# A graph network on one core: all dense tiles of layer 2 in one stage, with reshaped products, norms and relu

## The chip, the cores and the metric

The kernel runs on one core of a Trainium2 chip. The metric is the device time of one execution in microseconds (us). The work is in float32 throughout. The engines are TensorE (PE in the rows, its weight loads PEld), VectorE (DVE), ScalarE (ACT), GpSimd (POOL) and SyncE (SP), each with its own instruction stream; they meet through semaphores. TensorE's granted clock is given as a share of 2.4 GHz, and its two levels here are 1.0 (2.4 GHz) and 0.5 (1.2 GHz).

## The reference, cut to what matters

```python
def sage_conv(x, src, dst, Wl, Wr, b):
    agg = segment_sum(x[src], dst) / clip(deg, 1.0)[:, None]
    return agg @ Wl.T + x @ Wr.T + b

# 100000 nodes, 25000 edges; widths 64 -> 128 -> 128 -> 64
h = relu(batchnorm(sage_conv(x, ..., Wl0, Wr0, b0), g0, be0))
res = h
h = relu(batchnorm(sage_conv(h, ..., Wl1, Wr1, b1), g1, be1)) + res
u = sage_conv(h, ..., Wl2, Wr2, b2)
x = layernorm(x + u)
x = layernorm(x + relational_conv(x, ..., edge_type_32))
```

Most nodes have no edge that ends in them. For those rows the aggregate is zero and every layer is plain arithmetic on the row itself: two products with a relu each, a residual, a third product, and the two layer norms. These are the **dense rows**: 196 tiles of 512 nodes. The rows of the edges (25000 sources and as many targets, in 49 groups of 512) are computed beside them and written over them later.

## The kernel before, in words

The program is a chain of stages with a barrier between two of them. Each stage is a `with ExitStack()` block with its own tiles and semaphores. Two of them matter here, with a short look at others for the prices of operations.

**The layer-2 stage** (L1909 to L2173) goes over the 49 edge groups. For group g: GpSimd gathers four 128x128 blocks of `agg1` (L2002) with indices that SyncE has loaded from `slot_home` into `idx` (L1945). TensorE transposes them (L2013), forms the second-layer product of the sources from `h0` and the transposed aggregate (L2023, L2024), then the third-layer products of sources (L2039) and targets (L2030). It sums messages over runs of equal targets (`GroupSums.add`, L277, ten products, and `carry`, L284, four). ScalarE makes the copies and relus (L2078, L2082, L2086). VectorE makes the selection matrices (L262, L264), the residuals (L2123, L2127), the copies and sums (L2132 to L2145) and the means (L297). SyncE loads `h0`, `xe`, `h0t`, `h1t`, `xt` and the broadcast row `run_dst_tile` for later groups into rings of two buffers, and stores `ue`, `ut` and `agg_out`. Between these steps, in an order written out by hand in each engine's `group`, stand two dense tiles per edge group (`PER = 2`), so this stage does 98 of the 196 dense tiles.

**The dense stage** (L2176 to L2317) does the other 98 dense tiles, two per edge group, and the edge rows of the last layer: GpSimd copies two index columns into `idx` (L2219), gathers four blocks of `agg2` (L2223) and scatters four blocks of `x1` (L2231); VectorE adds, takes the moments with `bn_stats` and `bn_aggr`, and normalizes (L2281 to L2300, the parts 0 to 3 of `rows`). Rings here have four buffers.

**One dense tile** is the class `DenseRows` (L1683). TensorE: `first` (L1753, L1754) multiplies a 128x256 tile `xT`, which holds two halves of 64 features, by `W0_top` and `W0_bot`, 128-row weights of which 64 rows are zero. `second` (L1761) is one product of 512 columns. `third` (L1771, L1775) has two products of 256 columns with `U_x` and four of 128 with `U_h`. ScalarE: `relu0` (L1801), `relu1` (L1807), for each of the two norms four Squares of 128x64 with an accumulator (L1813), and two roots (L1821). It also issues the load of the next `xT` (L1722). VectorE: the `residual` (L1862), `first_norm` (a reciprocal L1868, four operations L1871 that read PSUM) and `second_norm` (L1878, L1882). The order in which an engine takes the steps of neighbouring tiles is that of the methods `tensor`, `scalar` and `vector`. In `tensor`, `third` of tile d waits until `first_norm` of tile d-2 has read the bank that it writes, and until the `residual` of tile d is there.

The 64-row products that the relations stage already uses (L2385) and the `tensor_reduce` of earlier stages are outside the change.

Of the kernel before, what the change touches and what calls it, by code (L numbers as in the profile page):

```python
# [300 lines left out]
def gnn_program(nc, x, src, dst, edge_type_32, Wl0, Wr0, b0, Wl1, Wr1, b1, Wl2, Wr2, b2,  # L301
# [181 lines left out]
    with persistent:  # L483
# [1197 lines left out]
        PER = 2  # L1681

        class DenseRows:  # L1683
# [4 lines left out]
            def __init__(self, makers, first, groups, h1_bank=None):  # L1688
                sb, psum, sem, ring = makers
                self.SLOTS = groups * PER  # L1690
                self.first_tile, self.n = first, PER * E_GROUPS
# [6 lines left out]
                self.o = sb("o", [P, 4, J, OUT])  # L1698
                small = sb("small", [P, 6, 4, J])
                self.sum1, self.std1, self.r1, self.sum2, self.std2, self.r2 = (small[:, i] for i in range(6))  # L1700
                self.pH0 = psum("dH0")
                self.pH1 = psum("dH1") if h1_bank is None else h1_bank
                self.pU = psum("pU", 2)
                self.loaded, self.stored = ring("d_loaded", self.SLOTS), ring("d_stored", 4)
                self.first_done, self.h0_ready, self.second_done, self.relu_done = (
                    sem(f"d_{n}") for n in ("first", "h0", "second", "relu"))
                self.h2_ready, self.u_done, self.y_done, self.o_done = (sem(f"d_{n}") for n in ("h2", "u", "y", "o"))

                self.n1, self.n2 = ([sem(f"d_{n}{k}") for n in ("square", "root", "recip")]
# [5 lines left out]
            def rows_of(self, d):  # L1715

                return TAIL_P if isinstance(d, int) and d + self.first_tile == D_GROUPS else P


            def load(self, eng, d, slot):  # L1720
                w = 2 * self.rows_of(d)
                eng.dma_start(self.xT[:, slot, 0:w], at(xT_dense, d + self.first_tile)[:, 0:w])\  # L1722
                    .then_inc(self.loaded[slot], 16)
# [12 lines left out]
            def store(self, eng, d, slot):  # L1736
                p = self.rows_of(d)
                eng.wait_ge(self.o_done, d + 1)
                eng.dma_start(at(out_dense, d + self.first_tile) if p == P else out_tail,
# [9 lines left out]
            def first(self, eng, d, slot, turn):  # L1749
                w = 2 * self.rows_of(d)  # L1750
                eng.wait_ge(self.loaded[slot], 16 * turn + 16)
                eng.wait_ge(self.h0_ready, d + 1)
                eng.matmul(self.pH0[:, 0:w], W0_top[:], self.xT[:, slot, 0:w], start=True, stop=True)  # L1753
                eng.matmul(self.pH0[:, w:2 * w], W0_bot[:], self.xT[:, slot, 0:w], start=True, stop=True)\  # L1754
                    .then_inc(self.first_done, 1)

            def second(self, eng, d, slot):
                w = 4 * self.rows_of(d)
                eng.wait_ge(self.h0_ready, d + 2)
                eng.wait_ge(self.relu_done, d + 1)  # L1760
# [24 lines left out]
            def tensor(self, eng, d, slot, turn, bank_read=None):  # L1785
# [3 lines left out]
                if bank_read:  # L1789
                    bank_read()  # L1790
# [873 lines left out]
```

## Time and profile before

| what | value |
|---|---|
| device time, three runs | 3547.43, 3548.95, 3551.23 us (median 3548.95) |
| the profiled execution | 3547.14 us, span of its instructions 3545.4 us |
| mean granted TensorE clock | 0.847 |
| busy: TensorE, VectorE, ScalarE, GpSimd | 2901.2, 2065.9, 1314.0, 1711.9 us (82, 58, 37, 48%) |
| DMA | 475.35 MB, mean 134 GB/s over the span |

The profiled execution's own time is 1.7 us over its span and 1.8 us below the median of the runs. The span has about ten stages, and the busy shares are means over stages with different limits; a stage must be read by its own stretch of time. In the table of slices the span is cut into 40 parts of 88.6 us. Matmuls are listed as records, two for each float32 product; a line that groups records gives their first start and the time up to their last end.

### The profile page before, as it was taken

The numbers are of one execution on the slowest core, as the hardware profiler recorded it, in microseconds if no ns is written. First come the engines' busy times: TensorE is split into PE (matmuls) and PEld (weight loads), VectorE is DVE, ScalarE is ACT, GpSimd is POOL, SyncE is SP. The second block draws the span as 40 slices with busy tenths as digits, with TensorE's granted clock in tenths as the row PEclk, the third lists the DMA queues.
The fourth block names the chain that finished last, engine by engine and source line by source line (L and its number), as shares of the span: only waits on it lengthen the run. The fifth ranks groups of instructions, "written<-read, shape, count | busy, mean of one in ns | idle before, by whom it ended". The sixth has DMA issues, their size and how long they took to land. (4 is left out here: it accounts for less than half of the span.)

```text
span 3545.4 us, 64808 instructions
## 1 busy us (share of the span) xinstructions
PE 2901.2 (82%) x15473; PEld 2311.8 (65%) x15473; DVE 2065.9 (58%) x6859; ACT 1314.0 (37%) x5067; POOL 1711.9 (48%) x1890
## 2 busy tenths in 40 slices
PE   3885399899999989969999999887777756777675
PEld 1784398767777754438888888665555534666665
DVE  3567744456666633336666666566655621777776
ACT  0000000045555544426666666576666611000000
POOL 2774376533333300012223223277777766677777
PEclk9998677799999999979999999998999955555555
DMA  4773255578878856655666666544444434223222
GB/s 147 208 212 96 62 135 132 124 167 186 186 184 186 185 155 192 193 146 154 183 174 173 180 182 170 132 80 80 82 78 81 72 106 123 71 69 75 73 72 58
DMA packets 581716, 475.35 MB, mean 134 GB/s; under 512 B 249409, under 2 KB 475849, under 8 KB 580707
## 3 DMA queue, kind: packets, MB, share of 16 engines
q1 hardware_dynamic: 494289, 383.92, 35.8%
q0 software_dynamic: 53824, 60.41, 15.7%
q10 hardware_dynamic: 33552, 30.46, 3.0%
q8 instruction: 16, 0.26, 0.0%
q14 instruction: 35, 0.29, 0.0%
HBM read 305.66 MB, written 170.09 MB: 134 GB/s over the span
## 5 line engine op out<-in xcount | busy, mean ns | idle before, releaser
L2002 POOL DMA_INDIRECT layer_A<-agg,layer_idx x196 | 196.2, 1001 | 802.0 <-DMA layer_idx<-slot_home 755.3
L1334 POOL DMA_INDIRECT layer_Z<-agg,layer_idx x196 | 187.0, 954 | 343.0 <-DMA layer_Z<-x_src 291.5
L277 PE MATMUL final_run_sums<-final_M,final_run_R 128*128 128x64 f32 x980 | 220.6, 422 | 144.5 <-DMA final_M<-msg_by_rel,final_idx 140.7
L277 PEld LDWEIGHTS final_run_sums<-final_M,final_run_R 128*128 128x128 f32 x980 | 212.8, 331 | 157.3 <-issue 154.5
L1474 DVE BATCH_NORM_STATS2 statD<-layer_pH 128x512 f32 (+1 forms) x196 | 136.7, 697 | 191.5 <-PE layer_pH L1363 191.4
L2223 POOL DMA_INDIRECT dense_A<-agg,dense_idx x196 | 201.0, 1026 | 91.1 <-issue 49.3
L1771 PE MATMUL dense_pU<-U_x,dense_xT 128*128 128x256 f32 x392 | 136.9, 434 | 122.1 <-DVE dense_dh L1862 122.1
L1122 POOL DMA_INDIRECT agg_Z<-in_x,agg_idx x196 | 191.0, 975 | 86.1 <-issue 46.5
L2492 POOL DMA_INDIRECT out<-final_o,final_idx x196 | 198.3, 1012 | 71.1 <-issue 58.8
L2483 POOL DMA_INDIRECT final_M<-msg_by_rel,final_idx x196 | 199.4, 1017 | 68.2 <-issue 45.7
L816 POOL DMA_INDIRECT lookup_xg<-in_x,lookup_idx x196 | 194.6, 993 | 60.8 <-issue 58.4
L2231 POOL DMA_INDIRECT x_by_rel<-dense_x,dense_idx x196 | 193.1, 985 | 63.1 <-issue 59.1
L1363 PE MATMUL layer_pH<-layer_h0d,Wr1T 128*128 128x512 f32 x392 | 199.7, 591 | 0.5 <-DVE statD L1474 0.4
L277 PE MATMUL agg_run_sums<-agg_xs,agg_run_R 128*128 128x65 f32 x980 | 151.8, 324 | 18.7 <-DVE agg_run_Q L264 14.8
L277 PEld LDWEIGHTS agg_run_sums<-agg_xs,agg_run_R 128*128 128x128 f32 x980 | 148.9, 241 | 22.6 <-DVE agg_run_Q L264 13.0
L1771 PEld LDWEIGHTS dense_pU<-U_x,dense_xT 128*128 128x128 f32 x392 | 69.5, 209 | 142.5 <-DVE dense_dh L1862 139.7
L1425 ACT ACTIVATE layer_h0d<-layer_pH,bn 128x512 f32<-128x512 f32 x196 | 151.1, 771 | 26.7 <-PE layer_pH L1357 26.1
L1775 PEld LDWEIGHTS dense_pU<-U_h,dense_dh 128*128 128x128 f32 (+1 forms) x784 | 134.7, 215 | 15.1 <-issue 0.9
L1626 DVE COPY bn_h<-bn_pH 128x512 f32<-128x512 f32 x49 | 33.9, 692 | 185.4 <-PE bn_pH L1578 185.4
L219 ACT ACTIVATE layer_agg_out<-layer_run_kept,weight_col 128x128 f32<-128x128 f32 x196 | 78.7, 401 | 164.9 <-DVE layer_run_kept L214 162.4
L860 PE MATMUL lookup_pTab<-lookup_rise,lookup_reached 98*128 98x129 f32 x784 | 103.2, 286 | 44.6 <-DVE lookup_tile_of L939 35.0
L1775 PE MATMUL dense_pU<-U_h,dense_dh 128*128 128x128 f32 (+1 forms) x784 | 134.8, 300 | 0.0
(380 smaller groups left out, 8127.9 us busy)
## 6 DMA issues: line engine op xcount, KB each, us to landing
layer_run_dst_tile<-dst_flat SPq DMA_DIRECT2D x98, 256.0 KB
h_dst<-bn_h SPq DMA_DIRECT2D x98, 256.0 KB
lookup_xd<-in_x SPq DMA_DIRECT2D x195, 128.0 KB
layer_xd<-in_x SPq DMA_DIRECT2D x195, 128.0 KB
xT_dense<-layer_xT SPq DMA_DIRECT2D x195, 128.0 KB
agg_run_dst_tile<-dst_flat SPq DMA_DIRECT2D x49, 256.0 KB
h_src<-layer_h0e SPq DMA_DIRECT2D x49, 256.0 KB
agg<-layer_agg_out SPq DMA_DIRECT2D x49, 256.0 KB
```

The source lines that it names most:

```text
L277: eng.matmul(self.place(slot, j), self.R[:, slot, self.FIRST[i] + j - i, :], message(i), start=j == 0 and i == 0, stop=False)
L816: eng.indirect_dma_start(xg[:, slot, j * IN:(j + 1) * IN], None, x, bass.IndirectOffsetOnAxis(ap=idx[:, slot, j:j + 1], axis=0))\
L1122: eng.indirect_dma_start(Z[:, slot, j, 0:IN], None, x, bass.IndirectOffsetOnAxis(ap=idx[:, slot, j:j + 1], axis=0))\
L1334: eng.indirect_dma_start(Z[:, slot, j, IN:P], None, agg0, bass.IndirectOffsetOnAxis(ap=idx[:, slot, j:j + 1], axis=0))\
L1363: eng.matmul(pH1[:, 0:w], Wr1T[:], h0d[:, slot % 2, 0:w], start=True, stop=True).then_inc(d_h1, 1)
L1771: eng.matmul(bank[:, h * 256:(h + 1) * 256], self.xT[:, slot, h * p:(h + 1) * p], U_x[:], start=True, stop=False)
L1775: ins = eng.matmul(bank[:, q * P:(q + 1) * P], self.h2[:, slot % 2, (2 * k + h) * p:(2 * k + h + 1) * p], U_h[:], start=False, stop=k == 1)
L2002: eng.indirect_dma_start(A[:, slot, j, :], None, agg1, bass.IndirectOffsetOnAxis(ap=idx[:, slot, j:j + 1], axis=0))\
L2223: eng.indirect_dma_start(A[:, slot, j, :], None, agg2, bass.IndirectOffsetOnAxis(ap=idx[:, slot, 0, j:j + 1], axis=0))\
L2231: eng.indirect_dma_start(x1_by_rel, bass.IndirectOffsetOnAxis(ap=idx[:, slot, 1, j:j + 1], axis=0), x1[:, slot, j, :], None).then_inc(scat ...
L2483: eng.indirect_dma_start(M[:, slot, j, :], None, msg_by_rel, bass.IndirectOffsetOnAxis(ap=idx[:, slot, 0, j:j + 1], axis=0))\
L2492: eng.indirect_dma_start(out, bass.IndirectOffsetOnAxis(ap=idx[:, slot, 1, j:j + 1], axis=0), o[:, slot, j, :], None, bounds_check=N_NODES ...
```

## The change

All 196 dense tiles move into the dense stage (`PER = 4`), the layer-2 stage keeps only the edge groups. The dense tile is reshaped:

- `first` uses two 64-row products, one on each half of `xT`, into two banks; the `U_x` part of `third` becomes four 64-row products of 128 columns. `pH0` and `pH1` have two banks each, `pU` four.
- The shift of `relu1` is folded into an added shift of `xT` on ScalarE (`shift_rows`, 128x256), its scale into the weights `Wr1s`; `relu1` becomes the maximum in the residual, one `scalar_tensor_tensor` of 128x512 that reads PSUM.
- Each norm has one Square of 128x256 on ScalarE and one `tensor_reduce` on VectorE in place of four Squares with accumulators.
- Gathers and scatters take their indices directly from `slot_idx` and `rel_pos`, in GpSimd loops that are unrolled over all 49 groups; the small index copies and loads go.
- The edge rings of the layer-2 stage have four buffers in place of two, and `run_sums` two banks.

```diff
-        PER = 2
+        PER = 4
...
-                eng.matmul(self.pH0[:, 0:w], W0_top[:], self.xT[:, slot, 0:w], start=True, stop=True)
-                eng.matmul(self.pH0[:, w:2 * w], W0_bot[:], self.xT[:, slot, 0:w], start=True, stop=True)\
-                    .then_inc(self.first_done, 1)
+                for k, W in enumerate((W0_top, W0_bot)):
+                    half = slice(k * IN, (k + 1) * IN)
+                    eng.matmul(self.pH0[:, k, 0:w], W[half], self.xT[half, slot, 0:w], start=True, stop=True)\
+                        .then_inc(self.first_done, 1)
...
+            def third_x(self, eng, d, slot):
+                p = self.rows_of(d)
+                eng.wait_ge(self.y_done, d + 1)
+                for h in range(2):
+                    for k in range(2):
+                        half = slice(k * IN, (k + 1) * IN)
+                        eng.matmul(self.place(d, slot, h, k), self.xT[half, slot, h * p:(h + 1) * p],
+                                   U_x[half, k * P:(k + 1) * P], start=h == 0, stop=False)
+            def third_h(self, eng, d, slot):
+                eng.wait_ge(self.h2_ready, d + 3)
...
+            def tensor(self, eng, d, slot):
+                self.third_x(eng, d, slot)
+                if self.exists(d + 2):
+                    self.first(eng, d + 2, (slot + 2) % self.SLOTS)
+                if self.exists(d + 1):
+                    self.second(eng, d + 1, slot + 1)
+                self.third_h(eng, d, slot)
...
+                eng.activation(self.xT[:, slot, 0:w], self.xT[:, slot, 0:w], ACT.Identity, bias=self.shift[:, 0:1])\
+                    .then_inc(self.shifted, 1)
...
             def residual(self, eng, d, slot):
                 w = 4 * self.rows_of(d)
-                eng.wait_ge(self.relu_done, d + 2)
-                h2 = self.h2[:, slot % 2, 0:w]
-                eng.tensor_tensor(h2, h2, self.h0[:, slot % 4, 0:w], ALU.add).then_inc(self.h2_ready, 1)
+                eng.wait_ge(self.second_done, d + 1)
+                eng.scalar_tensor_tensor(self.h2[:, slot % 2, 0:w], self.pH1[:, slot % 2, 0:w], self.shift[:, 2:3],
+                                         self.h0[:, slot % 4, 0:w], ALU.max, ALU.add).then_inc(self.h2_ready, 1)
+            def sum_squares(self, eng, d, slot, norm, junk, sums):
+                p = self.rows_of(d)
+                eng.wait_ge(norm[0], d + 1)
+                eng.tensor_reduce(sums[0:p, slot % 4], junk[0:p, slot % 2], AX.X, ALU.add).then_inc(norm[1], 1)
...
             def vector(self, eng, d, slot, turn):
                 if self.exists(d - 1):
-                    self.first_norm(eng, d - 1, slot + 3)
+                    self.sum_squares(eng, d - 1, slot + 3, self.n1, self.sq1, self.sum1)
                 if self.exists(d + 1):
                     self.residual(eng, d + 1, slot + 1)
+                if self.exists(d - 2):
+                    self.sum_squares(eng, d - 2, slot + 2, self.n2, self.sq2, self.sum2)
+                if self.exists(d - 1):
+                    self.first_norm(eng, d - 1, slot + 3)
                 if self.exists(d - 3):
                     self.second_norm(eng, d - 3, (slot - 3) % self.SLOTS, turn - 1 if slot < 3 else turn)
...
                     rows(g, slot, turn, 0)
                     rows(g, slot, turn, 1)
+                    dense.vector(eng, PER * g, PER * slot, turn)
                     rows(g, slot, turn, 2)
-                    dense.vector(eng, PER * g, PER * slot, turn)
                     dense.vector(eng, PER * g + 1, PER * slot + 1, turn)
+                    dense.vector(eng, PER * g + 2, PER * slot + 2, turn)
                     rows(g, slot, turn, 3)
+                    dense.vector(eng, PER * g + 3, PER * slot + 3, turn)
...
-                    eng.wait_ge(i_loaded[slot], 16 * turn + 16)
+                    slot = h % RING
+                    if h >= RING:
+                        eng.wait_ge(s_A, h - RING + 1)
...
-                                               bass.IndirectOffsetOnAxis(ap=idx[:, slot, j:j + 1], axis=0))\
+                                               bass.IndirectOffsetOnAxis(ap=slot_idx[:, t:t + 1], axis=0))\
...
                     if more:
                         turn_rows(g + 1, s1, t1)
                     eng.wait_ge(c_O, g + 2)
-                    runs.add(eng, g, slot, lambda i: msg[:, slot, i, :])
-                    eng.wait_ge(c_relu, g + 2)
-                    dense.tensor(eng, PER * g, PER * slot, turn)
+                    runs.add(eng, g, slot % 2, lambda i: msg[:, slot % 2, i, :])
                     if more:
                         second(g + 1, s1, t1)
-                    runs.carry(eng, g, slot)
-                    dense.tensor(eng, PER * g + 1, PER * slot + 1, turn,
-                                 (lambda: eng.wait_ge(c_relu, g + 3)) if more else None)
+                    runs.carry(eng, g, slot % 2)
                     if more:
+                        third_t(g + 1, s1)
                         third(g + 1, s1)
-                        third_t(g + 1, s1)
...
+                    if not isinstance(g, int) or 0 < g < E_GROUPS - 3:
+                        eng.wait_ge(s_u, g)
+                        load_e(g + 3, (slot + 3) % RING)
+                        eng.wait_ge(s_ut, g)
+                        load_t(g + 3, (slot + 3) % RING)
                     if not isinstance(g, int) or g + 2 < E_GROUPS:
                         eng.wait_ge(runs.selected, (J + 1) * g + J + 1)
-                        runs.load(eng, g + 2, slot)
+                        runs.load(eng, g + 2, two)
```

In the diff the pieces are, in order: the class `DenseRows`, VectorE's order in the dense stage, the gather in the layer-2 stage, TensorE's order in that stage, and SyncE's, where the loads now stand ahead of the row of targets. ScalarE's order for tile d becomes: the load of an `xT`, the Square of norm 1 of d-1, the Square of norm 2 of d-2, `shift_rows` of d+3, root 1 of d-1, `relu0` of d+2, root 2 of d-2.

At the start of the dense stage a short chain of small operations on VectorE and TensorE (`fold`, `twice`, `shift`, `Wr1s`) makes the folded weights and shifts, and the first `shift_rows` wait for it.

## Rows read from the trace of the kernel before

**Rows 1.** The page: granted TensorE clock in 40 equal slices, in tenths

```profile
PEclk9998677799999999979999999998999955555555
```

**Rows 2.** Windows: span, busy us per engine (instructions), granted clock, DMA share, GB/s

```profile
90.00:300.00 210.00, 175.38 (x1452) 166.96 (x1451) 124.58 (x366) 8.43 (x41) 159.09 (x166) 0.99 0.79 209
405.00:690.00 285.00, 260.92 (x1739) 256.27 (x1738) 125.88 (x437) 0.00 (x0) 199.86 (x243) 0.77 0.58 134
1646.70:2226.00 579.30, 579.30 (x3615) 479.40 (x3614) 392.96 (x1230) 379.67 (x1765) 164.54 (x164) 1.00 0.66 177
2350.00:2800.00 450.00, 333.15 (x1417) 244.97 (x1417) 272.33 (x1222) 292.07 (x1609) 329.31 (x393) 0.92 0.45 81
```

**Rows 3.** Timeline: start us, duration us, engine, line; first work of three stages

```profile
1562.84 1.76 SPq L1722 DMA_DIRECT2D layer_xT<-xT_dense  x4
...
2286.57 0.18 POOL L2219 COPY dense_idx<-slot_idx 128x4 int32<-128x4 int32 x1 [41.23 <-POOLq L111]
...
2857.03 0.35 SPq L2338 DMA_DIRECT2D relations_idx<-weight_home  x1
```

**Rows 4.** Groups of TensorE instructions, 1646.7 to 2226 us: count | busy us, mean ns

```profile
L2013 PE MATMUL layer_pA<-ident,layer_A 128*128 128x128 f32 x164 | 24.9, 274 | 0.0
```

**Rows 5.** Source L2219: index copies on GpSimd, duration ns min/median/max, first and last start

```profile
L2219 POOL COPY dense_idx<-slot_idx x49: 183/197/672, 2286.6 to 2828.2; 128x4 int32 x40, 128x4 int32<-128x4 int32 x9
```

**Rows 6.** Groups of GpSimd instructions, 2350 to 2806 us: busy us, mean ns | idle before

```profile
L2223 POOL DMA_INDIRECT dense_A<-agg,dense_idx x159 | 163.6, 1029 | 73.1 <-issue 39.7 <-POOL dense_idx L2219 33.4
L2231 POOL DMA_INDIRECT x_by_rel<-dense_x,dense_idx x160 | 157.2, 983 | 48.7 <-issue 48.7
```

**Rows 7.** Timeline, TensorE, part of one group in the layer-2 stage

```profile
1986.83 1.06 PE L2039 MATMUL layer_pO<-W_msg,layer_h 128*128 128x128 f32 x8
...
1989.06 2.42 PE L277 MATMUL layer_run_sums<-layer_msg,layer_run_R 128*128 128x64 f32 x20
1991.32 1.08 PE L1761 MATMUL layer_pH<-layer_dh,Wr1T 128*128 128x512 f32 x2
1992.23 0.59 PE L1753 MATMUL layer_dH<-layer_xT,W_top 128*128 128x256 f32 x2
...
1993.09 0.59 PE L1771 MATMUL layer_pU<-U_x,layer_xT 128*128 128x256 f32 x2
...
1994.85 1.02 PE L2023 MATMUL layer_pH<-layer_h,Wr1T 128*128 128x512 f32 x2
```

**Rows 8.** Timeline, VectorE in the dense stage, and the TensorE wait behind it

```profile
2508.70 0.86 DVE L1871 SCALAR_TENSOR_TENSOR dense_y<-dense_pU,dense_small,biasC_row 128x64 f32<-128x64 f32 x4
...
2509.48 0.68 DVE L1862 TENSOR_TENSOR dense_dh<-dense_dh 128x512 f32<-128x512 f32 x1
...
2510.08 0.17 DVE L1878 RECIPROCAL dense_small<-dense_small 128x4 f32<-128x4 f32 x1
...
2510.22 0.70 PE L1771 MATMUL dense_pU<-U_x,dense_xT 128*128 128x256 f32 x2 [1.65 <-DVE dense_dh L1862]
...
2510.28 0.42 DVE L1882 TENSOR_TENSOR dense_o<-dense_y,dense_small 128x256 f32<-128x256 f32 x1
```

**Rows 9.** Groups by form: count | busy us, mean ns of one | idle before

```profile
L1801 ACT ACTIVATE dense_dh<-dense_dH,bn 128x512 f32<-128x512 f32 x97 | 75.3, 776 | 10.9 <-PE dense_dH L1754 10.9
...
L935 DVE SCALAR_TENSOR_TENSOR lookup_match<-lookup_pTab,src_col,lookup_number 128x128 f32<-128x128 f32 x196 | 54.6, 338 | 2.2 <-PE lookup_pTab L860 2.2
...
L2406 ACT ACTIVATE relations_xrT<-relations_pT 128x256 f32<-128x256 f32 x57 | 21.8, 383 | 131.3 <-PE relations_pT L2375 131.3
...
L442 DVE TENSOR_REDUCE order_n_falls<-order_falls 98x1 f32<-98x256 f32 x1 | 0.4, 420 | 0.0
```

**Rows 10.** Timeline, TensorE at a granted clock of 0.5: 128-row and 64-row products

```profile
597.73 4.53 PE L277 MATMUL agg_run_sums<-agg_xs,agg_run_R 128*128 128x65 f32 x20 [0.52 <-DVE agg_run_Q L264]
...
2901.66 1.12 PE L2385 MATMUL relations_pM<-relations_W,relations_xrT 64*128 64x64 f32 x8 [0.88 <-DMA relations_W<-rel_weights,relations_idx]
2902.71 0.69 PE L2375 MATMUL relations_pT<-ident,relations_xr 128*128 128x128 f32 x2
```

More of the change, by code:

```diff
@@ L1782, in start_tensor @@
-                self.first(eng, 1, 1, 0)
-                self.second(eng, 0, 0)
-            def tensor(self, eng, d, slot, turn, bank_read=None):
-                if bank_read and self.exists(d + 2):
-                    self.first(eng, d + 2, *later(slot, turn, 2, self.SLOTS))
-                if bank_read:
-                    bank_read()
+                eng.wait_ge(self.s_fold, 1)
+                eng.matmul(self.pU[:, 0, 0:P], ones[:], self.fold[:], start=True, stop=True).then_inc(self.s_rows, 1)
@@ L1810, in squares, with shift_rows @@
-            def squares(self, eng, d, slot, norm, rows, junk, sums):
-                p = self.rows_of(d)
-                for q in range(J):
-                    ins = eng.activation(junk[0:p, slot % 2, q, :], rows[:, q, :], ACT.Square,
-                                         accum_out=sums[0:p, slot % 4, q:q + 1])
-                ins.then_inc(norm[0], 1)
+                self.third_h(eng, d, slot)
+            def shift_rows(self, eng, d, slot, turn):
+                w = 2 * self.rows_of(d)
+                eng.wait_ge(self.loaded[slot], 16 * turn + 16)
+                eng.activation(self.xT[:, slot, 0:w], self.xT[:, slot, 0:w], ACT.Identity, bias=self.shift[:, 0:1])\
+                    .then_inc(self.shifted, 1)
@@ L1969, in group @@
-                    if not isinstance(g, int) or g + 3 < E_GROUPS:
-                        load_e(g + 3, (slot + 1) % 2)
-                        load_t(g + 3, (slot + 1) % 2)
-                    dense.stores(eng, g, slot)
-                dense.start_sync(eng)
-                for h in range(2):
-                    load_idx(h, h)
+                        store_u(g + 1, 1 - two)
+                for h in range(RING):
                     load_e(h, h)
                     load_t(h, h)
-                    runs.load(eng, h, h)
@@ L1979, in _ @@
-                eng.wait_ge(s_A, 1)
-                load_idx(2, 0)
+                    if h < 2:
+                        runs.load(eng, h, h)
                 store_u(0, 0)
-                load_e(2, 0)
-                load_t(2, 0)
-                group(0, 0, 0)
-                group(1, 1, 0)
-                loop_from(eng, 2, E_GROUPS - 3, 2, group)
-                for g in range(E_GROUPS - 3, E_GROUPS):
-                    group(g, g % 2, g // 2)
-                dense.finish_sync(eng)
+                for g in range(RING):
+                    group(g, g, 0)
@@ L1990, in _ @@
+                loop_from(eng, RING, E_GROUPS - 5, RING, group)
+                for g in range(E_GROUPS - 5, E_GROUPS):
+                    group(g, g % RING, g // RING)
                 for slot in range(2):
@@ L2160, in group @@
+                    runs.keep(eng, g, two)
+                    eng.wait_ge(agg_stored[two], 16 * (2 * turn + slot // 2) + 16)
+                    runs.means(eng, two, agg_out[:, two, :].rearrange("p (j f) -> p j f", j=J), weight_col, g)
                     if more:
```

300 lines of the change are left out of this document (143 added, 157 removed).

## The prediction

> **What bounds the kernel now.** I read the slices first, then windows over single stages, then timelines inside them. The slices show a full TensorE clock for most of the layer-2 and dense stages and half clock in everything behind them [rows 1]. The first work of three stages gives their lengths: layer 2 723.7 us (1562.84 to 2286.57), dense 570.5 us (to 2857.03), together 1294.2 us [rows 3]. Only these two stages change.
>
> In the layer-2 stage TensorE is busy for 579.30 of 579.30 us at clock 1.00, with DMA at a share of 0.66 [rows 2]. The 164 transposes in that stretch are 41 groups [rows 4], so a group takes 14.13 us; 49 groups take 692 us, and 31 us lie around them. This stage is bound by TensorE.
>
> In the dense stage TensorE is busy for 74%, ScalarE for 65%, VectorE for 61% [rows 2]. The index copies start 541.6 us apart from first to last over 48 steps, 11.28 us per group [rows 5]. GpSimd issues eight indirect DMAs per group of about 1.0 us with 0.3 us between, and idles 33.4 us in 40 groups on its own index copies [rows 6]: 8 x 1.3 + 0.8 is the period. So the stage is bound by GpSimd, and the 49 groups leave 18 us around them. TensorE has time to spare there, and still must wait up to 1.65 us for a residual [rows 8].
>
> **The layer-2 stage after.** A tile costs TensorE 1.77 us for `first` and `second` (1991.32 to 1993.09) and 1.76 for `third` (to 1994.85) [rows 7], 3.53 in all. Two fewer leave 14.13 - 7.06 = 7.07 us of TensorE per group. Three limits now lie close together:
> - TensorE: 7.07 us at full clock.
> - The chain through one group: `add` 2.26 us (1989.06 to 1991.32), two products of 512 columns 0.91 + 1.08, then relu 0.78, residual 0.68, third product 1.06, copy 0.42, five hand-overs of 0.06 [rows 7 to 9]. That makes 7.5 us. The carry and the target product fit beside relu and residual. The selections (about 2 us of VectorE) are behind the previous group's sums and beside `add`.
> - DMA: 177 GB/s x 14.13 us is 2.50 MB per group; two dense loads and two stores of 131 KB each, 0.52 MB, go, 1.98 MB stay. At the rate of the fastest long stretch, 209 GB/s, that is 9.5 us; at 177/0.66 = 268 GB/s, a share of one, 7.4 us [rows 2]. SyncE now issues five loads ahead of the row of targets, but two groups before its use; four buffers cover the rest.
>
> The bounds are 7.5 and 9.5 us. I take 8.4, near the middle, because no long window shows a mean share over 0.79, while the deeper rings keep more transfers waiting. The 31 us around the groups stay (two more groups loaded at the start, but no wait for an index load). 49 x 8.4 + 31 = **443 us**. The index loads and GpSimd's waits for them cost nothing now, since TensorE covers them, and give nothing. GpSimd's 5.2 us for four gathers lie under 8.4.
>
> **The dense stage after.** First the engines alone, per tile. GpSimd: no copies, 8 x 1.3 = 10.4 us per group of four tiles, 2.6. ScalarE: relu 0.78, three passes of 128x256 between 0.38 (a copy from PSUM) and 0.5, two roots of 0.3, a load issue of 0.3: about 3.0; `relu1` and eight Squares go, `shift_rows` comes [rows 9]. VectorE: two reductions of 0.34 (0.42 less the overlap of 0.08 that consecutive operations show), residual 0.63, the norms 0.98 and 0.62, and a quarter of the edge rows. Those are 272.33 us over 40 groups, 6.8, less 2 x 2.2 for tiles, so 2.4 per group [rows 2, 8]. Sum 2 x 0.34 + 0.63 + 0.98 + 0.62 + 0.6 = 3.5. TensorE: 3.53, less what pairs save. None of them gives the period; the order of steps does.
>
> In `tensor`, `third_x` of tile d waits for the first norm of d-2, and now stands **ahead** of `first` and `second`. `second` of d+1 feeds the residual of d+1. In `vector` the first norm of d-1 stands **behind** that residual and behind a reduction. The next `third_x` waits for this norm. So each tile goes once through TensorE and VectorE in series:
> - hand-over 0.06 [rows 8];
> - `third_x` and `first`, twelve records of 64 rows. Unpaired they would be 0.88 + 0.86 = 1.74 us. At half clock eight 64-row records take 1.12 us (0.140 each) where twenty 128-row ones take 4.53 (0.227 each) [rows 10]: a ratio of 0.62 with the fill of the run, and 0.5 if overlap is whole. Bounds 0.87 and 1.08, taken 0.97 as the run here is longer;
> - `second` to its end 1.08, hand-over 0.05;
> - residual from PSUM. An STT of 128 columns takes 0.338, a tensor_tensor of 512 takes 0.68, and 0.60 to the next start [rows 8, 9]; I take 0.63;
> - the reduction, 0.34 (98x256 takes 0.42 [rows 9]);
> - reciprocal and four STT to their end, 0.20 + 0.86 [rows 8].
>
> Sum 4.19 us. The second norm (0.62), the other reduction (0.34) and 1.2 us of edge rows fit beside TensorE's 2.1 us; parts 0 and 1 of the edge rows come in one gap and overrun it, about 0.4 per group, 0.10 per tile. The clock in this stage was 0.92 at a similar load [rows 2]; TensorE's 2.1 us at 0.92 give 0.18 more. Period 4.47 us. 196 x 4.47 = 876. Around it 18 us as before, 4 for the chain that makes weights and shifts (eight hand-overs with small operations, bounds 2 and 6), 4 for one more tile of filling and draining: **902 us**.
>
> ScalarE's chain (Square of d-1, reduction, root) has a whole tile of slack. The unrolled GpSimd loops have no row of their own; bounds are no cost and 0.3 us per DMA, which 17.9 - 10.4 us of slack cover.
>
> **Sum.** 443 + 902 = 1345 against 1294.2: 51 us more. 3547.1 + 51 = 3598; the median of the runs lies 1.8 above the profiled execution, so **3600 us**.
>
> A rule of the Trainium skill speaks against the change as well. Here the relations stage goes from eight 64-row records to a transpose, and that one starts at 2902.71, before the modelled end 2902.78 of the products, so the row shows no pause [rows 10]. The page "TensorEngine Tiling (Array Packing)", section "Key Properties", says that changing the tiling mode drains TensorE. By the row the sum stays as it is; by the rule it would be that of the third case below.
>
> **The cases.**
> 1. Forecast, the serial chain at about 4.5 us and a group of 8.4: 3600 us. Chance 0.38.
> 2. Faster: TensorE's clock stays full and it is TensorE's chain, not DMA, that times the edge groups. Then 7.5 us per group (399 us), pairs overlap wholly and edge rows are hidden: 4.19 - 0.10 = 4.09 per tile (828 us). 1227 us, 68 less: 3481. For it: clock 1.00 in the layer-2 stage. Against it: 0.92 in the dense stage, and DMA has never run at the share that it needs. It decides at a tile of 4.31 us if a group takes 8.0. Chance 0.27.
> 3. Each change between 64 and 128 rows empties the array: the tail of a product, 1.08 - 0.91 = 0.17, twice per tile, 0.34 x 196 = 67 more: 3667. Chance 0.11.
> 4. The change doesn't do what it says: products in pairs follow each other. 0.77 more per tile: 151 more, 3751. Rows 10 speak against it, at half clock and with 64 columns only. Chance 0.12.
> 5. The clock falls more often, as in the stage from 405 to 690 us, where short products with gaps got 0.77 [rows 2]. TensorE's 2.1 us become 2.73, 4.92 per tile, 990 us, and a group 9.5, 497 us: 193 more than before, 3740. Chance 0.12.
>
> **The numbers.** A measurement of this kernel can tell about 0.2% (7 us) from no change. Cases 1 and 3 to 5 are slower, case 2 faster; 0.03 of each side of the border lies within 7 us. Faster 0.24, same 0.06, slower 0.70. The range goes from case 2's time to case 5's: 3485 to 3740, with a tenth left out on either side. The forecast's own range is 3550 to 3650.
>
> **What would show it.** Right: the dense stage lasts about 900 us with TensorE waiting once per tile at `third_x` for the first norm, and VectorE at the residual for `second`; GpSimd has slack there; the layer-2 stage lasts about 440 us with a DMA share over 0.75. The pairs: `third_x` and `first` start 0.9 to 1.1 us before `second`. Wrong: a tile under 4.2 us, a wait of `third_x` that is absent, or a group at 7.5. A clock far from 0.92 in either stage moves it to cases 2 or 5.

## The result and the profile after

| what | before | after |
|---|---|---|
| device time, median (runs) | 3549.23 us (3547.43 to 3551.23) | 3608.43 us (3600.12 to 3612.64) |
| ratio, 95% interval | | 1.0163 [1.0151, 1.0176] |
| profiled execution, its span | 3547.14, 3545.4 us | 3600.12, 3598.4 us |
| layer-2 stage | 723.7 us | 470.4 us |
| dense stage | 570.5 us | 878.0 us |
| both | 1294.2 us | 1348.4 us |

The kernel is slower by 1.6%, 59 us between the medians and 53 between the profiled executions; 3600 us was forecast. The two stages are 54 us longer together, which is all of it: layer 2 became 253 us shorter and the dense stage 308 longer. Their bounds come from the timeline of the changed kernel, the first work of each stage; they answer to [rows 3]:

```profile
1560.45 0.35 SPq L1986 DMA_DIRECT2D layer_h<-h_src  x1
...
2030.88 0.29 DVE L1919 TENSOR_SCALAR dense_fold<-ident,bn 128x128 f32<-128x128 f32 x1 [2.96 <-PEq L111]
...
2908.85 0.35 SPq L2350 DMA_DIRECT2D relations_idx<-weight_home  x1
```

Windows over the inside of the two stages (length, busy us per engine, granted clock, DMA share, GB/s), beside [rows 2]:

```profile
1646.00:2010.00 364.00, 329.08 (x2120) 273.93 (x2119) 221.77 (x573) 85.02 (x123) 151.06 (x154) 0.92 0.90 220
2100.00:2850.00 750.00, 529.77 (x3770) 358.60 (x3772) 589.79 (x2348) 429.20 (x1071) 339.02 (x341) 1.00 0.37 82
```

In the layer-2 stage the DMA share rose from 0.66 to 0.90 and TensorE is no longer busy throughout. In the dense stage no engine is full: VectorE 79%, TensorE 71%, ScalarE 57%, GpSimd 45%. A stage in which nobody is full can be bound by an order of steps; the timelines and e1 below show that this one is.

The timeline of TensorE in that stage, one tile and the start of the next:

```profile
2503.33 0.71 PE L1779 MATMUL dense_pU<-U_x,dense_xT 64*128 64x128 f32 x8 [1.32 <-DVE dense_y L1902]
2503.87 0.38 PE L1759 MATMUL dense_dH<-dense_xT,W_top 64*128 64x256 f32 x1
2503.88 0.38 PE L1759 MATMUL dense_dH<-dense_xT,W_bot 64*128 64x256 f32 x1
...
2504.41 1.12 PE L1766 MATMUL dense_dH<-dense_dh,dense_Wr1s 128*128 128x512 f32 x2
2505.37 1.05 PE L1788 MATMUL dense_pU<-U_h,dense_dh 128*128 128x128 f32 x8
2507.68 0.71 PE L1779 MATMUL dense_pU<-U_x,dense_xT 64*128 64x128 f32 x8 [1.26 <-DVE dense_y L1902]
```

and that of VectorE beside it:

```profile
2505.57 0.75 DVE L1885 SCALAR_TENSOR_TENSOR dense_dh<-dense_dH,dense_shift,dense_dh 128x512 f32<-128x512 f32 x1 [1.36 <-PE dense_dH L1766]
2506.24 0.41 DVE L1891 TENSOR_REDUCE dense_small<-dense_sq 128x4 f32<-128x256 f32 x1
2506.57 0.17 DVE L1897 RECIPROCAL dense_small<-dense_small 128x4 f32<-128x4 f32 x1
2506.76 0.86 DVE L1902 SCALAR_TENSOR_TENSOR dense_y<-dense_pU,dense_small,biasC_row 128x64 f32<-128x64 f32 x4
```

Read them as one thread. TensorE ends `second` at 2505.53, VectorE starts the residual at 2505.57, ends the first norm at 2507.62, and TensorE starts the next `third_x` at 2507.68. Each engine names the other as what released it. The terms are 1.08 + 1.12 + 0.04 + 0.67 + 0.33 + 0.19 + 0.86 + 0.06 = 4.35 us. From 2100 to 2850 us the starts of `third_x` are 4.38 us apart in the mean: three tiles of four take 4.35 or 4.36, the fourth, with parts 0 and 1 of the edge rows in VectorE's gap, takes 4.41, and every sixteenth about 4.67. The totals of the waits in that stretch (us, times, longest) show TensorE's wait in every tile and VectorE's at the residual in three of four, 129 times; in the fourth the edge rows fill it:

```profile
ACT dense_small L1846 <- DVE dense_small L1891: 256.6, 224, 1.8
PEld dense_pU L1779 <- DVE dense_y L1902: 254.3, 172, 1.8
PE dense_pU L1779 <- DVE dense_y L1902: 221.5, 172, 1.6
DVE dense_dh L1885 <- PE dense_dH L1766: 132.2, 129, 1.4
```

In the layer-2 stage a group takes 9.17 us, from the first and last means of the groups, 48 steps apart (line L297):

```profile
L297 DVE TENSOR_TENSOR layer_agg_out<-layer_run_sums,weight_col x49: 407/415/417, 1587.3 to 2027.5; 128x256 f32<-128x256 f32 x49
```

The longest waits for a transfer there are those of VectorE for the row of targets (waits, 1646 to 2010 us):

```profile
DVE layer_run_R L262 <- DMA layer_run_dst_tile<-dst_flat: 76.4, 36, 5.2
```

### The profile page after: what moved, and what is told of

The parts are those of the page before. It is cut to its first block and busy times, and to the rows that moved or that the text cites. A ratio compares the mean times of both kernels' runs of the same rounds, so it can differ in the third digit from the quotient of the medians.

```text
span 3598.4 us, 62629 instructions
## 1 busy us (share of the span) xinstructions
PE 2796.2 (78%) x16263; PEld 2172.2 (60%) x16263; DVE 2203.7 (61%) x7259; ACT 1087.6 (30%) x2323; POOL 1707.1 (47%) x1792
## 5 line engine op out<-in xcount | busy, mean ns | idle before, releaser
L2040 POOL DMA_INDIRECT layer_A<-agg,slot_idx x196 | 192.9, 984 | 553.3 <-POOLq L111 317.0
L2247 POOL DMA_INDIRECT x_by_rel<-dense_x,rel_pos x196 | 196.1, 1001 | 423.1 <-DVE dense_x L2310 378.3
L1779 PE MATMUL dense_pU<-U_x,dense_xT 64*128 64x128 f32 x1568 | 141.1, 299 | 248.0 <-DVE dense_y L1902 248.0
L1788 PEld LDWEIGHTS dense_pU<-U_h,dense_dh 128*128 128x128 f32 x1568 | 205.9, 191 | 96.3 <-issue 92.8
L1885 DVE SCALAR_TENSOR_TENSOR dense_dh<-dense_dH,dense_shift,dense_dh 128x512 f32<-128x512 f32 x196 | 146.5, 747 | 155.5 <-PE dense_dH L1766 155.5
L2237 POOL DMA_INDIRECT dense_A<-agg,slot_idx x196 | 192.9, 984 | 100.7 <-issue 59.4
L1766 PE MATMUL dense_dH<-dense_dh,dense_Wr1s 128*128 128x512 f32 x392 | 221.5, 647 | 0.0
L1788 PE MATMUL dense_pU<-U_h,dense_dh 128*128 128x128 f32 x1568 | 207.1, 275 | 2.7 <-DVE dense_dh L1885 2.7
L1846 ACT ACTIVATE dense_small<-dense_small,eps_col 128x4 f32<-128x4 f32 x392 | 116.5, 297 | 304.8 <-DVE dense_small L1891 295.9
L1902 DVE SCALAR_TENSOR_TENSOR dense_y<-dense_pU,dense_small,biasC_row 128x64 f32<-128x64 f32 (+1 forms) x784 | 168.4, 277 | 6.9
```

What stands on the lines that cost most here:

```text
L1766: eng.matmul(self.pH1[:, slot % 2, 0:w], self.Wr1s[:], self.h0[:, slot % 4, 0:w], start=True, stop=True)\
L1779: eng.matmul(self.place(d, slot, h, k), self.xT[half, slot, h * p:(h + 1) * p], U_x[half, k * P:(k + 1) * P], start=h == 0, stop=False)
L1788: ins = eng.matmul(self.place(d, slot, h, k), self.h2[:, slot % 2, (2 * k + h) * p:(2 * k + h + 1) * p], U_h[:], start=False, stop=h == 1)
L2040: eng.indirect_dma_start(A[:, slot, j, :], None, agg1, bass.IndirectOffsetOnAxis(ap=slot_idx[:, t:t + 1], axis=0))\
L2237: eng.indirect_dma_start(A[:, slot, j, :], None, agg2, bass.IndirectOffsetOnAxis(ap=slot_idx[:, t:t + 1], axis=0))\
L2247: eng.indirect_dma_start(x1_by_rel, bass.IndirectOffsetOnAxis(ap=rel_pos[:, t:t + 1], axis=0), x1[:, slot, j, :], None).then_inc(scattered ...
```

## The experiments

The periods below are from the profiled executions: a tile is the time from the first to the last `dense_o` over 195 steps (4.32 us in the changed kernel, with the quicker ends of the stage in it), a group that from the first to the last `layer_agg_out` over 48. The layer-2 stage scatters between executions: six profiles with the same code in it gave 454.2 to 479.1 us, so that up to 25 us between two profiled executions can come from there. The tile scatters by less than 0.01 us. Ratios are against the kernel before on the same chip. It took 3549 us where the changed kernel ran, 3546 for e1, e2, e4 and e5, 3544 for e3, e6, e7 and e8, and 3537 for e9 to e11, so across these sets the ratios compare kernels, and the times carry up to 12 us of the chip.

| run | time, us | ratio [95%] | tile, us | group, us |
|---|---|---|---|---|
| changed kernel | 3608.43 | 1.0163 [1.0151, 1.0176] | 4.32 | 9.17 |
| e1, `second` first | 3442.26 | 0.9708 [0.9692, 0.9725] | 3.50 | 9.31 |
| e2, no pairs | 3734.15 | 1.0529 [1.0512, 1.0547] | 4.95 | 9.36 |
| e3, targets first | 3575.84 | 1.0099 [1.0076, 1.0121] | 4.32 | 8.68 |
| e4, reduction last | 3552.49 | 1.0025 [1.0009, 1.0041] | 4.08 | 8.91 |
| e5, before with direct indices | 3494.67 | 0.9859 [0.9842, 0.9875] | | |
| e6, fewer loads | 3558.22 | 1.0047 [1.0030, 1.0063] | 4.32 | 8.35 |
| e7, e1 and accumulators | 3422.14 | 0.9655 [0.9639, 0.9671] | 3.51 | 9.04 |
| e8, e1 without pairs | 3439.60 | 0.9705 [0.9684, 0.9725] | 3.60 | 8.81 |
| e9, e1 and e3 | 3407.15 | 0.9625 [0.9609, 0.9641] | 3.50 | 8.65 |
| e10, e9, accumulators, `relu0` first | 3447.57 | 0.9750 [0.9734, 0.9767] | 3.69 | 8.61 |
| e11, e9, `relu0` first | 3403.60 | 0.9623 [0.9607, 0.9639] | 3.50 | 8.36 |

**e1: cut the series.**

```diff
             def tensor(self, eng, d, slot):
-                self.third_x(eng, d, slot)
-                if self.exists(d + 2):
-                    self.first(eng, d + 2, (slot + 2) % self.SLOTS)
                 if self.exists(d + 1):
                     self.second(eng, d + 1, slot + 1)
+                if self.exists(d + 2):
+                    self.first(eng, d + 2, (slot + 2) % self.SLOTS)
+                self.third_x(eng, d, slot)
                 self.third_h(eng, d, slot)
```

> The changed kernel with one order changed: TensorE takes `second` of d+1 and `first` of d+2 ahead of `third_x` of d. Theory (a tile goes in series through TensorE and VectorE, 4.36 us in the changed kernel's dense stage): `second` no longer waits behind the first norm of d-2, the series is cut, and VectorE's own work, 589.8 us busy for 172 tiles = 3.43 per tile, becomes the bound: 3.5 to 3.7 per tile, 196 x 0.75 = 147 us less than 3608, so 3440 to 3475. TensorE's wait at `third_x` goes. Rival (VectorE's work with its small gaps is already the bound, TensorE's waits follow from it): no change, 3600 to 3615.

Four lines in another order, no work more or less, and the time falls to 3442 us, in the range of the theory (161 us by the ratios, and 0.82 us in each of 196 tiles is 161). `third_x` no longer waits for the first norm. The windows of this kernel show VectorE at 476.41 of 500 us, 95%:

```profile
2100.00:2600.00 500.00, 444.36 (x3092) 300.90 (x3094) 476.41 (x1940) 334.58 (x880) 281.43 (x283) 1.00 0.44 102
```

The rival falls: a VectorE that was 79% busy had room.

**e2: take the pairs away.**

```diff
-                    eng.matmul(self.pH0[:, k, 0:w], W[half], self.xT[half, slot, 0:w], start=True, stop=True)\
+                    eng.matmul(self.pH0[:, k, 0:w], W[:], self.xT[:, slot, 0:w], start=True, stop=True)\
...
-                        eng.matmul(self.place(d, slot, h, k), self.xT[half, slot, h * p:(h + 1) * p],
-                                   U_x[half, k * P:(k + 1) * P], start=h == 0, stop=False)
+                        eng.matmul(self.place(d, slot, h, k), self.xT[:, slot, h * p:(h + 1) * p],
+                                   U_x[:, k * P:(k + 1) * P], start=h == 0, stop=False)
```

> The changed kernel with the products of `first` and `third_x` on all 128 rows, the other half of the weights being zero, so that no two of them run side by side. Theory (series): `third_x` and `first` take 1.74 us in place of the 1.08 in the trace (start of `third_x` to start of `second`), 0.66 more on each tile's chain, although TensorE idles 1.26 us per tile: 129 us more, 3720 to 3750. Rival (VectorE's work is the bound): TensorE's 1.26 us of idle time takes up the 0.66, no change.

The tile grew by 0.64 us, 125 us over 196, and the time by 126 (130 by the ratios). TensorE idled 1.26 us per tile and could not use it: time added to a link of a series is paid in full, whatever the busy share says. It also shows that the pairs do overlap. In a plain tile two terms moved, where the theory had one of 0.66: `third_x` and `first` take 1.87 us in place of 1.08, `second` 1.02 in place of 1.12, together 0.69. Every tile is then 5.03 or 5.04 us, and the edge rows no longer stand out.

**e8: no pairs, but with `second` first.** The edits of e1 and e2 together.

> The changed kernel with `second` and `first` ahead of `third_x`, and 128-row products in place of the pairs. Theory (in that order TensorE is in parallel with VectorE, so its extra 0.66 us per tile are paid only above VectorE's 3.50): TensorE's work is 3.1 + 0.66 less two switches = 3.6 to 3.8 per tile, 20 to 60 us above the reordered kernel's 3442, 3462 to 3500. Rival (the pairs are in series in this order too): 129 us above, 3571.

The same 0.64 us of TensorE work cost 0.10 us of tile here (3.60 against 3.50). In the new order TensorE runs beside VectorE, and the extra is paid only as far as TensorE's own work passes the 3.50 us of e1: its four steps take 0.86 + 0.87 + 0.89 + 0.89 = 3.51 us, and it is busy for 488.43 of 500 us:

```profile
2100.00:2600.00 500.00, 488.43 (x3012) 402.80 (x3012) 465.00 (x1880) 321.73 (x856) 273.33 (x274) 1.00 0.41 99
```

The tile is in the theory's range, the time of 3440 us is below it and no higher than e1's 3442. The span of this profile is 13 us shorter than e1's: the layer-2 stage took 23 us less (454.2 and 477.6), which is its scatter, the dense stage 17 us more (733.3 and 716.2), and the stages ahead of layer 2, which the edit doesn't touch, 7 us less (it starts at 1557.9 and 1565.3).

**e4: take only the reduction out of the series.**

```diff
             def vector(self, eng, d, slot, turn):
...
-                if self.exists(d - 2):
-                    self.sum_squares(eng, d - 2, slot + 2, self.n2, self.sq2, self.sum2)
                 if self.exists(d - 1):
                     self.first_norm(eng, d - 1, slot + 3)
+                if self.exists(d - 2):
+                    self.sum_squares(eng, d - 2, slot + 2, self.n2, self.sq2, self.sum2)
```

> The changed kernel with the reduction of the second norm (0.33 us on VectorE) placed behind the first norm instead of ahead of it; no work is added or removed. Theory (series): the reduction leaves the chain, but the second root, the next Square and the first root on ScalarE come later and the first norm may wait up to 0.2 us for its root: a tile of 4.05 to 4.2 us, 30 to 60 us less, 3548 to 3578. Rival (VectorE's work is the bound): the same work, no change.

4.08 us per tile, 0.24 less of the 0.33 that left the chain: 46 us over 196 tiles. The time fell by 56 us (49 by the ratios), with a wide spread (3541.68 to 3570.42). The same instructions, moved behind the norm, are partly free.

**e5: one part of the change alone, in the kernel before.** GpSimd's loop of the dense stage is taken from the changed kernel: indices directly from `slot_idx` and `rel_pos`, unrolled.

> The kernel before with one part of the change alone: in the dense stage GpSimd takes its indices from the two arrays, in a loop unrolled over 49 groups, and copies none. Theory (GpSimd's issue bounds that stage, 11.28 us per group): 8 issues of 1.3 = 10.4 to 10.6 us per group, 33 to 43 us less than 3549, 3506 to 3516. Rival (the group is bound by the gather's arrival and VectorE, the copies lie beside it, or unrolled instructions come late): 3540 or more.

More than expected, 51 us (1.4%). GpSimd of this kernel now issues without a pause. From the first scatter of one group to that of the next it takes 10.19 us here, and 10.16 in the mean of the stage where the kernel before took 11.22: 1.06 us over 48 steps are the 51:

```profile
2511.70 1.00 POOL L2230 DMA_INDIRECT x_by_rel<-dense_x,rel_pos  x1 [0.30 <-issue]
...
2515.57 0.97 POOL L2230 DMA_INDIRECT x_by_rel<-dense_x,rel_pos  x1 [0.30 <-issue]
2516.84 0.99 POOL L2220 DMA_INDIRECT dense_A<-agg,slot_idx  x1 [0.30 <-issue]
...
2521.89 1.00 POOL L2230 DMA_INDIRECT x_by_rel<-dense_x,rel_pos  x1 [0.30 <-issue]
```

This part of the change was a gain by itself. In the changed kernel it is probably worth little, since GpSimd is busy there for 45%; no run takes it out again.

**e3 and e6: what bounds the layer-2 stage.** e3 puts the transfer that VectorE waits for ahead of the five loads in SyncE's group; e6 leaves out one load, `h0t`, 13% of the group's bytes.

```diff
                     two = slot % 2
+                    if not isinstance(g, int) or g + 2 < E_GROUPS:
+                        eng.wait_ge(runs.selected, (J + 1) * g + J + 1)
+                        runs.load(eng, g + 2, two)
                     if not isinstance(g, int) or 0 < g < E_GROUPS - 3:
...
-                    if not isinstance(g, int) or g + 2 < E_GROUPS:
-                        eng.wait_ge(runs.selected, (J + 1) * g + J + 1)
-                        runs.load(eng, g + 2, two)
```

> The changed kernel; in the layer-2 stage SyncE issues the broadcast row of targets ahead of the five loads instead of behind them. Theory (the DMA engines' throughput bounds the stage, share 0.90 and 220 GB/s in the changed kernel): VectorE's wait for the row, 76.4 us in 364 us, only moves to another transfer, a change of 15 us at most, 3593 to 3615. Rival (the row's place in the queue makes the wait): 50 to 80 us less, 3530 to 3560.

```diff
-                    eng.dma_start(h0t[:, slot, :], at(h0_dst, h)).then_inc(t_loaded[slot], 16)
+                    if isinstance(h, int) and h < RING:
+                        eng.dma_start(h0t[:, slot, :], at(h0_dst, h)).then_inc(t_loaded[slot], 16)
+                    else:
+                        eng.sem_inc(t_loaded[slot], 16)
```

> The changed kernel; in the layer-2 stage `h0t` is loaded for the first four groups only and its old content is used afterwards, so 0.26 of 1.98 MB per group are left out (the targets' residual is wrong from group 4 on). Theory (throughput of DMA): 8.9 us per group x 1.72/1.98 = 7.7, just above the chain of 7.5: 45 x 1.2 = 50 to 60 us less, 3545 to 3560. Rival (TensorE's chain with its dips of the clock bounds the group): less than 10 us.

Neither theory had e3 right: 8.68 us per group, and 33 us less in the time, 23 by the ratios; the stage itself took 446.9 us for 470.4. Over all profiles, the four kernels with the targets first took 8.36 to 8.68 us per group, and the six others with all loads 8.81 to 9.36, so the effect is outside the scatter; the means are 8.58 and 9.10, which is 26 us over 49 groups. e6, with 13% fewer bytes, took 8.35 us, 0.8 less than the changed kernel, where throughput alone would have given 1.2, and 50 us less in the time (41 by the ratios). VectorE's waits for the row from 1650 to 1950 us in the changed kernel, e3 and e6:

```profile
DVE layer_run_R L262 <- DMA layer_run_dst_tile<-dst_flat: 64.1, 30, 5.2
DVE layer_run_R L262 <- DMA layer_run_dst_tile<-dst_flat: 41.0, 21, 4.1
DVE layer_run_R L262 <- DMA layer_run_dst_tile<-dst_flat: 47.5, 36, 4.4
```

So the place of the row, last in the queue behind five loads, costs about 0.5 us per group. How much of e6's 0.8 us are the bytes isn't shown: without `h0t` only four loads stand ahead of the row, and the wait for it fell as well. That the bytes set most of the group is what a DMA share of 0.91 to 0.99 in these stretches suggests, no run separates it. In e3 the same bytes went at 234 GB/s with a DMA share of 0.97, where the changed kernel had 219 GB/s at 0.91 in that stretch; e6 had 215 GB/s at 0.94. A share near one doesn't stand for one rate.

**e9: both orders.** The edits of e1 and e3 together.

> The changed kernel with both orders changed: `second` and `first` ahead of `third_x`, and the row of targets ahead of the five loads. Theory (the two stages are apart, so the gains add): 0.75 us x 196 from the first and about 25 us from the second, 3415 to 3430. Rival (the gain from the row was the scatter of the layer-2 stage, 454 to 478 us over the profiles of one and the same code): 3440 to 3450.

The gains add up: 3407 us, 3.75% faster than the kernel before. That it is below the theory's 3415 goes with the chip; the ratio on the first chip's 3549 us gives 3416. e1 and e3 gained 4.55 and 0.64% of the kernel before, e9 5.38%.

**e7, e10, e11: what comes after the series.** e7 gives the Squares of the second norm their accumulators back, on top of e1; e10 adds e3 and puts `relu0` ahead of the first root on ScalarE; e11 is e10 without the accumulators.

```diff
-                eng.activation(self.sq2[0:p, slot % 2], self.y[0:p, slot % 4], ACT.Square).then_inc(self.n2[0], 1)
+                for q in range(J):
+                    ins = eng.activation(self.sq2[0:p, slot % 2, q, :], self.y[0:p, slot % 4, q, :], ACT.Square,
+                                         accum_out=self.sum2[0:p, slot % 4, q:q + 1])
+                ins.then_inc(self.n2[1], 1)
...
-                if self.exists(d - 2):
-                    self.sum_squares(eng, d - 2, slot + 2, self.n2, self.sq2, self.sum2)
```

> The changed kernel with `second` and `first` ahead of `third_x`, and the second norm as before the change: four Squares with accumulators on ScalarE, no reduction on VectorE. Theory (VectorE's work bounds the reordered kernel, busy 95%, 3.50 us per tile): VectorE has 0.33 us less per tile; ScalarE comes to about 3.2 and TensorE has 3.1, so 3.25 to 3.35 per tile, 30 to 50 us less than the reordered kernel's 3442: 3392 to 3412. Rival (hand-overs or ScalarE take over at once): 3435 to 3450.

The theory falls by the tile: 3.51 us against 3.50, although VectorE's share went from 95% to 88% (437.74 of 500 us). So VectorE's work alone doesn't set this tile, or something else takes over at the same length, as the rival said. The profiled executions of the two are 17 us apart (3431.7 and 3448.5 us of span), and 13 of them are the layer-2 stage, 464.1 against 477.6. I took from the waits (TensorE's `second` on `relu0`) that `relu0` stood badly behind the root:

```diff
             def scalar(self, eng, d, slot, turn):
...
-                if self.exists(d - 1):
-                    self.root(eng, d - 1, slot + 3, self.n1, self.sum1, self.std1)
                 if self.exists(d + 2):
                     self.relu0(eng, d + 2, slot + 2)
+                if self.exists(d - 1):
+                    self.root(eng, d - 1, slot + 3, self.n1, self.sum1, self.std1)
```

> Both orders as in the run before, the second norm with accumulators on ScalarE, and `relu0` of d+2 ahead of the first root. Theory (with accumulators the tile stayed at 3.51 us because `second` waits for `relu0`, which stands behind the root and so behind VectorE's reduction): the wait of `second` goes, ScalarE and TensorE work of 3.2 remains, 3.25 to 3.35 per tile, 30 to 50 us less than with both orders alone: 3375 to 3395. Rival (the first norm now waits for its root instead, ScalarE's order only moves the wait): 3410 to 3425.

That was wrong too, and the other way: 3.69 us per tile, 40 us slower than e9. The waits of e10 from 2100 to 2600 us name the new ones:

```profile
ACT dense_sq L1841 <- DVE dense_y L1905: 67.5, 117, 0.7
DVE dense_small L1900 <- ACT dense_small L1849: 63.0, 74, 1.3
```

VectorE's first norm now waits 63.0 us for its root, where e7 had 18.9, and ScalarE's second Square 67.5 us for the norm, where e7 had 5.9. TensorE's wait for `relu0` did not go: 44.9 us, and 46.2 in e7. So a wait was added and none taken away. The rival had the new wait, at a smaller price. What keeps `second` waiting for `relu0` in e10 is open.

> Both orders changed and `relu0` of d+2 ahead of the first root, without accumulators. Theory (VectorE's 3.43 us of work bound this form): 3.45 to 3.50 us per tile, at most 10 us from 3420. Rival (the wait behind the root bounds here too): 30 us less, 3390.

Without accumulators the same move changed nothing (3.50 us per tile), as the theory said; the wait for `relu0` went, and `third_x` waits for the first norm again (52.1 us in 70 waits from 2100 to 2600 us). 3403.6 us is as good as e9 within the intervals. e9 and e11 are the fastest; what bounds their tile at 3.50 us, with VectorE busy for 95% and e7's result against VectorE's work, stays open.

## Why the prediction was right, step by step, and where it was not

**The mechanism in the dense stage was right.** The forecast was a series through TensorE and VectorE, read from the order of steps alone, with TensorE waiting once per tile at `third_x` and VectorE at the residual. Both waits are there (VectorE's in three tiles of four), e1 cut the series by order alone, e2 paid the full price of an addition to a link, and e4 got back most of a link that was taken out.

**The terms of the series.** Forecast 4.19 us at full clock, measured 4.35:
- `third_x` and `first`: taken 0.97 between 0.87 and 1.08; it is 1.08, the upper bound. `second` behind them took 1.12 to its end and not 1.08.
- residual 0.67 for 0.63, the rest within 0.02.
- the overrun of the edge rows: forecast 0.10 per tile, measured 0.03 (4.38 for 4.35), 0.06 us in most groups and 0.32 in every fourth.
- **the clock was the wrong step here**: forecast 0.92 and 0.18 us for it, measured 1.00, which the prediction itself named as a sign of its faster case.

The tile came to 4.32 us over the whole stage, with its quicker ends, for a forecast of 4.47, the stage to 878 us for 902. The ends of the stage were 31 us and not 26.

**The layer-2 stage was mis-sized.** Forecast 8.4 us per group and 443 us, measured 9.17 and 470. The groups cost 38 us more than forecast; 10 of them are hidden because 21 us and not 31 lie around them. Three things were said of it: a chain of 7.5 us, which the trace shows where the stage runs undisturbed (7.6 us from one `add` to the next, 1806.55 to 1814.18), DMA near its limit, to which the share of 0.90 fits, and that the row of targets, issued behind five loads, would be covered by four buffers. The last was wrong. The row has two buffers, not four, and e3 shows some 0.5 us per group for its place. That wait also took the clock down in places in this stage, which the forecast left at full (last section). The 27 us lost here and the 24 us gained in the dense stage cancel; the 3600 us are nearer to 3608 than the steps deserve.

**The rule on tiling modes.** The case had two changes per tile at 0.17 us each, 67 us more. e1 and e8 differ only in the rows of these products, so their TensorE timelines give the price. e1, with 64-row `first` and `third_x`:

```profile
2303.93 1.02 PE L1766 MATMUL dense_dH<-dense_dh,dense_Wr1s 128*128 128x512 f32 x2
2304.89 0.48 PE L1759 MATMUL dense_dH<-dense_xT,W_top 64*128 64x256 f32 x1
...
2305.42 0.61 PE L1779 MATMUL dense_pU<-U_x,dense_xT 64*128 64x128 f32 x8
2305.97 1.16 PE L1788 MATMUL dense_pU<-U_h,dense_dh 128*128 128x128 f32 x8
2306.96 1.02 PE L1766 MATMUL dense_dH<-dense_dh,dense_Wr1s 128*128 128x512 f32 x2
```

and e8, all on 128 rows:

```profile
2307.12 1.02 PE L1765 MATMUL dense_dH<-dense_dh,dense_Wr1s 128*128 128x512 f32 x2
2307.98 0.59 PE L1758 MATMUL dense_dH<-dense_xT,W_top 128*128 128x256 f32 x2
...
2308.84 1.05 PE L1777 MATMUL dense_pU<-U_x,dense_xT 128*128 128x128 f32 x8
2309.73 1.06 PE L1786 MATMUL dense_pU<-U_h,dense_dh 128*128 128x128 f32 x8
2310.63 1.02 PE L1765 MATMUL dense_dH<-dense_dh,dense_Wr1s 128*128 128x512 f32 x2
```

From `second` to a 64-row `first` it takes 0.96 us, to a 128-row one 0.86. `third_h` behind a 64-row `third_x` takes 0.99, behind a 128-row one 0.89 or 0.90. So each change costs 0.10 us, in either direction. Each block of 64-row products takes 0.53 to 0.55 us where half of the 128-row time is 0.43 to 0.45, another 0.1. In the changed kernel one of the two changes stands on the chain, from `first` to `second`; the other follows TensorE's wait. Over the forecast's terms all of this is 0.11 + 0.04 = 0.15 us per tile, 29 us, not 67. The Trainium skill, page "TensorEngine Tiling (Array Packing)", section "Key Properties", says that a change of tiling mode drains TensorE. The trace agrees with a cost at each change, 0.10 us; whether it is a drain or the fill of the first pair no run tells apart. The prediction's row, which showed no pause, could not show it: here too the modelled end of `third_x` (2306.03) lies behind the start of `third_h`.

**The other cases.** Products that don't overlap (3751 us): excluded by e2. A clock that falls as in the stage from 405 to 690 us: not in the dense stage. The faster case needed a tile of 4.31 us with a group of 8.0; the tile came within 0.01 us of it, and the group missed it by more than a microsecond.

**GpSimd.** Its cover was right (45% busy after, with waits for `x1`), and e5 shows that the index copies were on the path before the change, as read; without them and the loop around them a group took 1.06 us less, where the prediction had 0.8 for the copies.

## What to carry to other kernels

When no engine of a pipelined stage is full, follow one item's waits from engine to engine: if they name each other in turn, the order inside each engine's list of steps is the bound, and an instruction that waits for an old item must not stand ahead of one that feeds the other engine. Work saved or added then counts by its place in that thread, not by the engine's busy share (the products without pairs cost 0.64 us per tile in one order and 0.10 in the other). Test a change of several parts by its order first: here a regression of 1.6% and a gain of 3.75% differ by two reordered lists.

## What was not expected of the hardware

TensorE's clock was full in the dense stage, where it idled about 1.3 us in every tile of 4.35 us and was 71% busy, and 0.92 in the dense stage before with 74% busy. The mean share doesn't tell these apart. The longest single wait differs, 1.6 us after and 4.8 before (waits of TensorE in the kernel before, 2350 to 2800 us):

```profile
PE dense_pU L1771 <- DVE dense_dh L1862: 103.1, 39, 4.8
```

In the layer-2 stage after, the clock fell in places behind single waits. The timelines of VectorE and TensorE show one (the idle time stands in brackets), and the 7.6 us group that follows once the clock is back:

```profile
1789.31 1.28 DVE L262 TENSOR_SCALAR layer_run_R<-layer_run_dst_tile,dst_col 128x512 f32<-128x512 int32 x4 [5.23 <-DMA layer_run_dst_tile<-dst_flat]
...
1791.64 2.08 PE L2076 MATMUL layer_pO<-W_msg,layer_h 128*128 128x128 f32 x8 [3.58 <-DVE layer_h L2148]
...
1794.42 4.50 PE L277 MATMUL layer_run_sums<-layer_msg,layer_run_R 128*128 128x64 f32 x20
...
1806.55 2.42 PE L277 MATMUL layer_run_sums<-layer_msg,layer_run_R 128*128 128x64 f32 x20 [0.27 <-DVE layer_msg L2164]
...
1814.18 2.44 PE L277 MATMUL layer_run_sums<-layer_msg,layer_run_R 128*128 128x64 f32 x20 [0.26 <-DVE layer_msg L2164]
```

VectorE waited 5.23 us for the row of targets, TensorE 3.58 us behind it. The twenty products that take 2.42 us at 2.4 GHz then took 4.50, and the windows around them have a granted clock of 0.50 to 0.52 from 1790 to 1800 us. So a late transfer can cost its own wait and then a group at the lower level. No length of wait follows from this: the clock was 0.56 from 1720 to 1730 us, behind a wait of 1.52 us, while waits of 1.58 us in the dense stage left it at 1.00. Nor does the order of the row alone decide it: the granted clock in this stage, 1650 to 1950 us, was 0.95, 0.95, 0.98 and 0.99 in the four kernels with the row first (e3, e9, e10, e11), and 0.90 to 0.98 in the six with the code of the changed kernel.
